# Attention ahead of all experts, and tokens sorted by expert through DRAM in two halves

## The chip, the core and the metric

One core of one Trainium2 chip runs the kernel. The metric is the device time of one execution in microseconds (us). PE is TensorE, DVE is VectorE, ACT is ScalarE, POOL is GpSimd, and SP is SyncE, which here issues transfers.

## What is computed

There are 8 batches of 128 tokens with 128 channels, in fp32:

```python
h = x @ cond_W[category[b]] + cond_b[category[b]]     # a 128x128 matrix for each batch
q, k, v = h @ Wq.T + bq, h @ Wk.T + bk, h @ Wv.T + bv # 16 heads of 8 channels
scores = (q @ Wq_lsr) @ (k @ Wk_lsr).T / sqrt(32)     # per head, causal, softmax
x = x + (softmax(scores) @ v) @ Wo.T + bo
du = zX * lap_channels(x) + zY * lap_tokens(x) + zR * x * (1 - x)
logits = du @ Wg                                      # 8 experts, the best 2 of each token
y_e = (silu(du @ W1[e]) * (du @ W2[e])) @ W3[e]       # hidden layer of 256
out = x + sum over the two best e of gate_e * y_e     # gates: softmax of the two logits
```

## The kernel before

The batches are taken in four pairs. The order of the work is written out by hand for each engine, with semaphores between the engines; every engine works through its own list in order, so a wait holds up all that stands behind it on that list.

**Start.** SP loads x, one 128x128 matrix per batch, and the experts' weights (`gather_weights`, L335, reads a batch's category into a register first). Wq_lsr and Wk_lsr are folded into the projection of k, so that scores are products over the 8 channels of a head. PE turns x, conditions it and projects it in two halves of four batches (`transpose_x`, `condition`, `project_q`, `project_k`, `project_v`, L1052 to L1090).

**Scores** (`scores`, L1091). A group is four heads of one batch, 32 groups in all. Each begins with a product in bf16 that puts the causal mask into PSUM (L1112). The first pair has DVE copy k once per head with all other heads' channels zeroed (`mask_keys`, L700), and scores of four heads are one fp32 product over all 128 channels (L1114). The other pairs have q and k cut into three bf16 parts (`first_part`, `second_part` on ACT, `first_rest`, `third_part` on POOL), which SP writes to DRAM and reads back as stacks of 72 rows (`through_dram`, L341); a head's scores are then one bf16 product (L1119).

**Softmax.** DVE takes the row maxima (`row_max`, L679), ACT the exponentials with their sums (`exps`, L533), PE turns the probabilities (`transpose_probs`, L1124), ACT or DVE copies them out of PSUM, and PE weighs the values with column tiles of 32 (`weigh_values`, L1134). The sums' inverses are turned and multiplied in afterwards, then come the output projection, the reaction and diffusion step (`project_out`, `first_residual`, `laplace_tokens`, `diffuse_channels`, `diffuse_tokens`), the gate's scores and the choice of two experts.

**Experts.** Every pair (256 tokens) passes all eight experts, in 16 slots of half a hidden layer each. A slot has three float32r products for each of u and v (`expert_up`, L1177: du and the weights are split into a high and a low part), a tanh on ACT (L575), two elementwise operations on DVE (`silu` L822, `gate_hidden` L831), and the product with W3 (`expert_down`, L1194). DVE adds the result times the token's gate to an accumulator (`add_expert`, L839); for an expert that wasn't chosen the gate is zero. While pair f passes its slots, the attention of pair f+1 and f+2 is placed between them (`group_at`, L92; `body`, L1294). The last slots of pair 2 and all of pair 3 have nothing between them. ACT, DVE and POOL split w1 and w2 during the first pair's attention (`round_w12`, `w1_rest`, `w2_rest`).

The result of each pair is stored by SP (`store`, L362).

## Time and profile before

| | us |
|---|---|
| median of 3 runs | 172.96 |
| lowest and highest | 172.87, 173.07 |
| the profiled execution | 172.05 |
| its span, first to last instruction | 170.3 |

The profile was taken in one execution of its own. The span is what the trace shows; the execution's own time is 1.75 us longer. Durations in rows are of single instructions; products on PE are pipelined, so what one costs is read from the distance of starts, and not from its duration. "Granted clock" is the share of full speed that TensorE's clock had. A row of groups gives line, engine, operation, output and inputs, shapes and count, then busy us and the mean ns of one, then idle time of the engine before them.

### The profile page before, as it was taken

What the parts mean: (1) busy time and instruction counts of PE and PEld (TensorE: products, weight loads), DVE (VectorE), ACT (ScalarE), POOL (GpSimd) and SP (SyncE); (2) the same over time, 40 slices, a digit from 0 to 9 for tenths busy, and PEclk for the clock granted to TensorE, in tenths of its full rate; (3) what the DMA queues carried; (4) which work ended last, traced back from release to release, by engine and by line L of the source; (5) the groups of instructions that cost most, each with busy time, mean ns of one, the idle gap of its engine ahead of it and who ended that gap; (6) DMA issues with size and microseconds to landing.
All of it is one profiled execution on the core that took longest, in us unless ns stands there. A gap on an engine that the chain in (4) does not pass through costs nothing.

```text
span 170.3 us, 3925 instructions
## 1 busy us (share of the span) xinstructions
PE 153.7 (90%) x1313; PEld 127.9 (75%) x1313; DVE 129.7 (76%) x386; ACT 95.6 (56%) x370; POOL 35.9 (21%) x74
## 2 busy tenths in 40 slices
PE   6997799805997999999999999999999999999982
PEld 6774455403565888888888888888888899989972
DVE  3549987931786777877989677878987779889883
ACT  0306799940487777776658766667567733332320
POOL 7924692292011210003101000050010013010000
PEclk9999999995699999999999999999999999999999
DMA  3779548113321321111101000000100000000001
GB/s 94 200 165 350 149 107 207 79 79 103 83 67 81 131 95 35 67 81 81 52 6 31 2 4 0 0 4 0 33 6 0 2 4 0 0 25 12 0 0 31
DMA packets 11016, 10.49 MB, mean 62 GB/s; under 512 B 1316, under 2 KB 10020, under 8 KB 10564
## 3 DMA queue, kind: packets, MB, share of 16 engines
q1 hardware_dynamic: 9524, 9.70, 18.7%
q10 hardware_dynamic: 1152, 0.43, 1.0%
q0 software_dynamic: 320, 0.12, 0.9%
q8 instruction: 10, 0.16, 0.4%
q14 instruction: 10, 0.08, 0.1%
HBM read 8.15 MB, written 2.10 MB: 60 GB/s over the span
## 4 chain that ended last, share of the span: by engine, by line
PE 73%; DMA 14%; DVE 4%; SPq 3%; ACT 2%; issue 2%; POOL 1%; DVEq 0%; POOLq 0%; ACTq 0%
PE ps_y L1203 17%; DMA stacks<-k_trip 11%; PE ps_uv L1189 10%; PE ps_uv L1190 7%; PE ps_uv L1191 7%; PE ps_t L1131 7%; PE ps_m L1145 5%; PE ps_s L1112 3%; PE ps_s L1119 3%; DMA cond_b_sb<-in_L_cond_b_dram 2%; SPq L348 1%; DMA q_trip<-qk_parts 1%; PE ps_s L1158 1%; ACT probs L543 1%; PE ps_s L1174 1%
## 5 line engine op out<-in xcount | busy, mean ns | idle before, releaser
L543 ACT ACTIVATE probs<-ps_s,neg_max 128x128 f32<-128x128 f32 x128 | 45.2, 371 | 12.1 <-DVE neg_max L681 11.5
L1189 PE MATMUL ps_uv<-duT_hi,w_hi 128*128 128x256 f32 x104 | 34.1, 328 | 0.0
L1203 PE MATMUL ps_y<-w_sb,hidden 128*128 128x128 f32 x208 | 32.8, 281 | 0.3 <-DVE acc L851 0.3
L828 DVE SCALAR_TENSOR_TENSOR silu_u<-tanh_u,ps_uv 128x256 f32<-128x256 f32 x48 | 20.2, 420 | 14.8 <-ACT tanh_u L575 14.1
L575 ACT ACTIVATE tanh_u<-ps_uv 128x256 f32<-128x256 f32 x52 | 20.1, 387 | 16.7 <-PE ps_uv L1191 15.1
L1191 PE MATMUL ps_uv<-duT_hi,w_lo 128*128 128x256 f32 x104 | 29.2, 281 | 0.0
L1190 PE MATMUL ps_uv<-duT_lo,w_hi 128*128 128x256 f32 x104 | 29.2, 280 | 0.0
L1203 PEld LDWEIGHTS ps_y<-w_sb,hidden 128*128 128x128 f32 x208 | 27.3, 191 | 0.7 <-issue 0.5
L543 ACT ACTIVATION_READ_ACCUMULATOR probs<-ps_s,neg_max 128x1 f32 x128 | 27.0, 211 | 0.0
L554 ACT ACTIVATE probsT<-ps_t 128x512 f32<-128x512 f32 x24 | 14.4, 599 | 17.7 <-PE ps_t L1131 17.7
L1189 PEld LDWEIGHTS ps_uv<-duT_hi,w_hi 128*128 128x128 f32 x104 | 19.6, 188 | 3.8 <-issue 3.6
L681 DVE TENSOR_REDUCE neg_max<-ps_s 128x4 f32<-128x512 f32 x32 | 21.8, 682 | 0.2 <-PE ps_s L1114 0.2
L1131 PE MATMUL ps_t<-ident,probs 128*128 128x128 f32 x128 | 20.4, 284 | 1.0 <-ACT probs L543 1.0
L836 DVE TENSOR_TENSOR hidden<-silu_u,ps_uv 128x256 f32<-128x256 f32 x48 | 20.2, 420 | 1.4
L1112 PE MATMUL ps_s<-causal_b,ident_b 128*128 128x512 bf16 x32 | 12.8, 399 | 8.7 <-DMA stacks<-k_trip 6.5
L1190 PEld LDWEIGHTS ps_uv<-duT_lo,w_hi 128*128 128x128 f32 x104 | 19.7, 189 | 0.1
L1191 PEld LDWEIGHTS ps_uv<-duT_hi,w_lo 128*128 128x128 f32 x104 | 19.6, 188 | 0.0
L1131 PEld LDWEIGHTS ps_t<-ident,probs 128*128 128x128 f32 x128 | 15.5, 147 | 4.0 <-issue 2.3
L851 DVE SCALAR_TENSOR_TENSOR acc<-ps_y,gates,acc 128x128 f32<-128x128 f32 x48 | 14.5, 343 | 0.0
L1145 PE MATMUL ps_m<-probsT,v_pad 128*32 128x128 f32 x256 | 14.1, 293 | 0.0
L1112 PEld LDWEIGHTS ps_s<-causal_b,ident_b 128*128 128x128 bf16 x32 | 3.1, 97 | 12.3 <-issue 11.5
L690 DVE COPY probsT<-ps_t 128x512 f32<-128x512 f32 x8 | 5.5, 686 | 8.6 <-PE ps_t L1131 8.6
(180 smaller groups left out, 253.3 us busy)
## 6 DMA issues: line engine op xcount, KB each, us to landing
w_nat<-in_L_ffn_W_dram SPq DMA_DIRECT2D x2, 1024.0 KB, 7.0
stacks<-q_trip SPq DMA_DIRECT2D x3, 576.0 KB
stacks<-k_trip SPq DMA_DIRECT2D x3, 576.0 KB
k_trip<-qk_parts SPq DMA_DIRECT2D x15, 64.0 KB, 3.1
q_trip<-qk_parts SPq DMA_DIRECT2D x9, 64.0 KB, 3.8
x_nat<-in_x_dram SPq DMA_DIRECT2D x2, 256.0 KB, 3.4
out_dram<-result SPq DMA_DIRECT2D x4, 128.0 KB, 1.8
cond_w_sb<-in_L_cond_W_dram SPq DMA_DIRECT2D x6, 64.0 KB, 3.3
```

Source lines behind the costliest of these rows:

```text
L543: last = nc.scalar.activation(probs[:, g % 2, c, :], ps_s[g % 2][:, T * c:T * c + T], ACT.Exp, bias=neg_max[:, g % 2, c:c + 1], accum_out= ...
L575: nc.scalar.activation(tanh_u[:, s % 2, :], uv_bank(f, s)[:, 0:2 * T], ACT.Tanh, scale=0.5)\
L681: nc.vector.tensor_reduce(neg_max[:, g % 2, :], ps_s[g % 2][:, :].rearrange("i (c j) -> i c j", c=QC), AX, ALU.max, negate=True).then_inc( ...
L828: nc.vector.scalar_tensor_tensor(silu_of(f, s), tanh_u[:, s % 2, :], 1.0, uv_bank(f, s)[:, 0:2 * T], ALU.add, ALU.mult).then_inc(silu_done, 1)
L836: nc.vector.tensor_tensor(hidden_of(f, s).rearrange("h b t -> h (b t)"), silu_of(f, s), uv_bank(f, s)[:, 2 * T:4 * T], ALU.mult).then_inc( ...
L1112: mm(ps_s[g % 2][:, :], ident_b[:, :], causal_b[:, :, :], start=True, stop=False, skip_group_check=True)
L1131: last = nc.tensor.transpose(ps_t[:, T * c:T * c + T], probs[:, g % 2, c, :], ident[:, :])
L1145: last = mm(ps_m[32 * c:32 * c + 32, T * b:T * b + T], v_pad[:, QC * b + c, 32 * r:32 * r + 32], probsT[:, g % 2, c, :], start=r == 0, sto ...
L1189: mm(into, w_hi, duT_hi[:, :], start=True, stop=False)
L1190: mm(into, w_hi, duT_lo[:, :], start=False, stop=False)
L1191: last = mm(into, w_lo, duT_hi[:, :], start=False, stop=True)
L1203: last = mm(ps_y[e % 2][:, D * b:D * b + D], hidden_of(f, s)[:, b, :], w3_sb[:, e, c, :], start=c == 0 and b == 0, stop=c == 1, skip_group ...
```

## The change

All attention is done first, in 16 steps of eight heads (half a batch), then come the experts.

- **Scores.** The channels of q and k are put in another order, by columns of Wq and of the folded matrix, so that 32 partitions hold four heads. For each of 4 slots, `k_slot` holds k with all channels but that slot's zeroed (made by DVE and ACT out of PSUM). The scores of four heads are one fp32 product over 32 partitions; two such products, of different partitions and into different PSUM banks, follow each other. The parts, the stacks and their way through DRAM are gone.
- **Softmax.** A step has two maxima of 512 columns, eight exponentials, eight turnings, one copy of 1,024 columns, always by DVE, and eight products with values.
- **Weights.** POOL alone splits w1 and w2.
- **Sorting.** For each half of the batches (512 tokens) there is a buffer in DRAM with a region of 512 rows per expert. DVE makes a 0/1 choice of experts, PE counts by small bf16 products how many tokens with the same expert come before (`positions`), and POOL sends each token's du, its line number and its gate, twice, to its places by indirect transfers of 128 rows of 520 bytes (`send_tokens`). The buffers are zeroed from SBUF by SP beforehand.
- **Tables.** From the counts, DVE and PE make a table of 15 tiles of 128 rows for each half: which expert and which row (`count_tiles`, `pass_tiles`, `write_table`). 15 is the most that can be needed; all 15 are always computed.
- **Tiles.** SP reads a tile's row from the table and loads it; PE turns four tiles at a time, ACT and DVE split them. For each tile PE reads the expert's number into a register, does three float32r products of 512 columns, turns the hidden layer, and does two fp32 products with W3. ACT multiplies by the gate, and POOL sends the 128 rows to their lines in another DRAM buffer (`return_tile`).
- **End.** SP loads a half's lines (512 KB), DVE adds the two of each token to x, and SP stores.
- **Order.** Places of pairs 0 and 1 are found during attention; pair 3's tail and places of pairs 2 and 3 lie between the first half's tiles.

The core of the diff:

```diff
+            def scores(n):
+                b, z = n // 2, n % 2
...
+                if n >= 2:
+                    pe.wait_ge(exp_done, n - 1)
+                for i in range(2):
+                    mm(s_bank(n, i), ident_b[:, :], causal_b[:, :, :], start=True, stop=False, skip_group_check=True)
+                for i in range(2):
+                    tile = slice(32 * (2 * z + i), 32 * (2 * z + i) + 32)
+                    last = mm(s_bank(n, i), qT[tile, b, :], k_slot[tile, b, :, :],
                               start=False, stop=True, skip_group_check=True)
...
+            def send_tokens(p):
+                s = p // 2
+                pool.wait_ge(fill_out, 32)
...
+                pool.wait_ge(placed, p + 1)
+                pool.wait_ge(pay_du, p + 1)
+                pool.wait_ge(pay_gate, p + 1)
                 for b in range(2):
+                    for k in range(TOPK):
+                        pool.indirect_dma_start(
+                            out=sorted_du[s], out_offset=bass.IndirectOffsetOnAxis(
+                                ap=place_i[:, p, 2 * b + k:2 * b + k + 1], axis=0),
+                            in_=pay[:, p, k, b, :], in_offset=None).then_inc(du_out[s], 16)
...
+            def return_tile(t):
+                s = half_of(t)
+                pool.wait_ge(y_cp, t + 1)
+                pool.indirect_dma_start(
+                    out=y_lines[s], out_offset=bass.IndirectOffsetOnAxis(
+                        ap=x_tile(t)[:, D:D + 1].bitcast(I32), axis=0),
+                    in_=y_tile[:, t % 4, :], in_offset=None).then_inc(y_out[s][t % 4], 16)
...
+            def load_tiles(s):
+                sp.wait_ge(table_done, 2 * s + 2)
+                sp.wait_ge(du_out[s], 16 * TOPK * HALF)
+                for t in range(TILES * s, TILES * s + TILES):
+                    row = sp.value_load(row_tab[0:1, s, t - TILES * s:t - TILES * s + 1], min_val=0, max_val=ROWS - T)
+                    sp.dma_start(x_tile(t), sorted_du[s][bass.ds(row, T), :]).then_inc(x_in[group_of(t)], 16)
...
+            def turn_x(g):
+                pe.wait_ge(x_in[g], 16 * size_of(g))
+                if g == 0:
+                    pe.wait_ge(exp_done, STEPS - 1)
...
+                for i in range(size_of(g)):
+                    last = nc.tensor.transpose(x_bank[:, T * i:T * i + T], x_tile(first_tile(g) + i)[:, 0:D], ident[:, :])
...
+            def expert_up(t):
...
+                if t >= 2:
+                    pe.wait_ge(hid_done, t - 1)
+                e = pe.value_load(expert_tab[0:1, s, i:i + 1], min_val=0, max_val=E - 1)
+                w_hi = w12_hi[:, bass.ds(e, 1), :].rearrange("d a n -> d (a n)")
+                w_lo = w12_lo[:, bass.ds(e, 1), :].rearrange("d a n -> d (a n)")
+                mm(uv_bank(t), duT_hi[:, g % 2, j, :], w_hi, start=True, stop=False)
+                mm(uv_bank(t), duT_lo[:, g % 2, j, :], w_hi, start=False, stop=False)
+                mm(uv_bank(t), duT_hi[:, g % 2, j, :], w_lo, start=False, stop=True).then_inc(uv_done, 1)
...
+                if m == STEPS + 1:
+                    turn_x(0)
+                if 2 <= m < STEPS + 2:
+                    transpose_probs(m - 2)
...
+            for t in range(1, 2 * TILES + 2):
+                if t == TILES:
+                    turn_x(GROUPS)
+                if t < 2 * TILES:
+                    experts[t] = expert_up(t)
...
+                if t == 9:
+                    positions(3)
...
+                if t >= 2:
+                    expert_down(t - 2, experts[t - 2])
+                if t - 1 < 2 * TILES:
+                    turn_hidden(t - 1)
```

POOL's list after the start, in the new order:

```diff
+            return_tile(0)
+            return_tile(1)
+            channel_terms(3)
+            for t in range(2, 5):
+                return_tile(t)
+            repeat_du(3)
+            for t in range(5, 7):
+                return_tile(t)
+            carry_gates(3)
+            send_tokens(3)
+            for t in range(7, 2 * TILES):
+                return_tile(t)
```

## Rows read from the trace of the kernel before

**Rows 1.** The page: busy time, share of the span and instructions of each engine.
```profile
PE 153.7 (90%) x1313; PEld 127.9 (75%) x1313; DVE 129.7 (76%) x386; ACT 95.6 (56%) x370; POOL 35.9 (21%) x74
```
**Rows 2.** Stages: length, busy us of PE, PEld, DVE, ACT, POOL, granted clock, DMA share, GB/s.
```profile
33.60:40.10 6.50, 0.00 (x0) 0.01 (x1) 2.08 (x3) 2.31 (x10) 5.39 (x5) 0.87 0.19 76
40.10:46.00 5.90, 5.88 (x46) 3.51 (x47) 2.85 (x7) 1.50 (x8) 0.00 (x0) 0.57 0.41 103
56.50:146.10 89.60, 89.50 (x848) 79.37 (x844) 73.73 (x230) 58.51 (x237) 8.90 (x22) 1.00 0.08 28
```
**Rows 3.** Timeline of PE, one slot of the tail: start, duration, instruction.
```profile
154.24 0.36 PE L1189 MATMUL ps_m<-duT_hi,w_hi 128*128 128x256 f32 x1
...
155.04 0.61 PE L1203 MATMUL ps_y<-w_sb,hidden 128*128 128x128 f32 x4
155.40 0.36 PE L1189 MATMUL ps_uv<-duT_hi,w_hi 128*128 128x256 f32 x1
```
**Rows 4.** Timeline of PE between two pairs: down products, turning, mask, scores.
```profile
85.67 0.60 PE L1131 MATMUL ps_t<-ident,probs 128*128 128x128 f32 x4
86.11 0.38 PE L1112 MATMUL ps_s<-causal_b,ident_b 128*128 128x512 bf16 x1
86.32 0.39 PE L1119 MATMUL ps_s<-stacks 72*128 72x128 bf16 x4
```
**Rows 5.** Timeline of PE around one weighing of values.
```profile
59.91 0.43 PE L1145 MATMUL ps_m<-probsT,v_pad 128*32 128x128 f32 x8
60.27 0.39 PE L1189 MATMUL ps_uv<-duT_hi,w_hi 128*128 128x256 f32 x1
```
**Rows 6.** Timeline of PE around one fp32 score product of the first pair.
```profile
21.14 1.02 PE L1114 MATMUL ps_s<-k_head,qk_all 128*128 128x512 f32 x2
22.00 0.72 PE L1067 MATMUL ps_uv<-xT,cond_w_sb 128*128 128x128 f32 x5
```
**Rows 7.** Timeline of ACT at the first exponentials.
```profile
16.89 0.37 ACT L543 ACTIVATE probs<-ps_s,neg_max 128x128 f32<-128x128 f32 x1 [0.58 <-DVE neg_max L681]
...
17.25 0.36 ACT L543 ACTIVATE probs<-ps_s,neg_max 128x128 f32<-128x128 f32 x1
```
**Rows 8.** Groups of instructions by line and shape, on ACT and DVE.
```profile
L681 DVE TENSOR_REDUCE neg_max<-ps_s 128x4 f32<-128x512 f32 x32 | 21.8, 682 | 0.2 <-PE ps_s L1114 0.2
L828 DVE SCALAR_TENSOR_TENSOR silu_u<-tanh_u,ps_uv 128x256 f32<-128x256 f32 x48 | 20.2, 420 | 14.8 <-ACT tanh_u L575 14.1
...
L575 ACT ACTIVATE tanh_u<-ps_uv 128x256 f32<-128x256 f32 x52 | 20.1, 387 | 16.7 <-PE ps_uv L1191 15.1
...
L690 DVE COPY probsT<-ps_t 128x512 f32<-128x512 f32 x8 | 5.5, 686 | 8.6 <-PE ps_t L1131 8.6
```
**Rows 9.** Timeline of SP's queue: loads at an address that a register holds.
```profile
4.18 0.34 SPq L338 DMA_DIRECT2D cond_w_sb<-in_L_cond_W_dram  x1
...
5.78 3.65 SPq L338 DMA_DIRECT2D cond_w_sb<-in_L_cond_W_dram  x4
```
**Rows 10.** Line 337, a register load: operation, count, ns min/median/max.
```profile
L337 SPq TENSOR_LOAD <-cat_row x6: 267/277/473, 2.0 to 8.4; - x6
L337 SPq FUSED_REGOPS  x6: 152/152/192, 2.5 to 8.7; - x6
```
**Rows 11.** Groups by line and shape, on POOL.
```profile
L482 POOL TENSOR_TENSOR w_lo<-w_nat,w_hi 128x512 fp32r<-128x512 f32 x4 | 5.5, 1373 | 0.8 <-ACT w_hi L616 0.8
...
L410 POOL DMA_DIRECT2D bo_rows<-in_L_attn_bo_dram x1 | 0.6, 557 | 0.0
```
**Rows 12.** Issues of transfers: count, KB each, median us from issue to landing.
```profile
w_nat<-in_L_ffn_W_dram SPq DMA_DIRECT2D x2, 1024.0 KB, 7.0
...
x_nat<-in_x_dram SPq DMA_DIRECT2D x2, 256.0 KB, 3.4
out_dram<-result SPq DMA_DIRECT2D x4, 128.0 KB, 1.8
...
proj_w<-in_L_attn_Wq_dram ACTq DMA_DIRECT2D x1, 64.0 KB, 3.0
...
bo_rows<-in_L_attn_bo_dram POOLq DMA_DIRECT2D x1, 64.0 KB, 3.2
```

More of the change, by code:

```diff
@@ L515, in _ @@
-            for f in range(PAIRS - 2):
-                body(f, True)
-            body(PAIRS - 2, False)
+            add_output_bias(0)
+            split_w12(0)
+            split_w12(1)
+            spread_inverses(0)
+            split_w12(2)
+            add_output_bias(1)
+            spread_inverses(1)
+            channel_terms(0)
+            split_w12(3)
+            spread_inverses(2)
+            repeat_du(0)
+            spread_inverses(3)
+            carry_gates(0)
+            send_tokens(0)
@@ new lines, in slots @@
+            def slots(half):
+                if half:
+                    act.wait_ge(k_low, 2)
+                else:
+                    act.wait_ge(k_mm, 2)
+                batches, bank = (slice(HALF, B), ps_u[:, :]) if half else (slice(2, HALF), ps_t[:, 0:256])
+                for i in (2, 3) if half else range(QC):
+                    last = nc.scalar.activation(k_slot[:, batches, i, :], bank.rearrange("h (b t) -> h b t", t=T),
+                                                ACT.Identity, bias=bk_slot[:, i:i + 1], scale=slot_rows[:, i:i + 1])
+                last.then_inc(k_high, 1)
@@ new lines, in copy_v, with exps @@
+            def copy_v(half):
+                bank = ps_u[:, :] if half else ps_s[1][:, 0:512]
+                act.wait_ge(v_mm, half + 1)
+                act.wait_ge(c_zero, 1)
+                first = HALF * QC * half
+                nc.scalar.activation(
+                    v_pad[:, first:first + HALF * QC, :].rearrange("j n (r x) -> j n r x", x=32 + DH)[:, :, :, 0:DH],
+                    bank.rearrange("j (n r d) -> j n r d", r=QR, d=DH), ACT.Copy).then_inc(v_cp, 1)
+            def exps(n, first, end):
+                b, z = n // 2, n % 2
+                for i in range(first, end):
+                    if i % QC == 0:
+                        act.wait_ge(max_done, 2 * n + i // QC + 1)
+                    if i == 0 and n >= 2:
+                        act.wait_ge(pT_done, n - 1)
+                    h = QC * (i % QC) + 2 * z + i // QC
+                    last = nc.scalar.activation(probs[:, z, i, :], ps_s[z][:, T * i:T * i + T], ACT.Exp,
+                                                bias=neg_max[:, z, i:i + 1], accum_out=row_sum[:, b, h:h + 1])
+                if end == 2 * QC:
+                    last.then_inc(exp_done, 1)
@@ L1045, in _ @@
-            for e in range(E - 2, E):
-                add_expert(PAIRS - 1, e)
+                if m == 2:
+                    slots(1)
+                if m % 4 == 1 and m >= 5:
+                    invert_sums((m - 5) // 2 + 1)
+                if m % 4 == 3 and m >= 7:
+                    first_residual(p)
+                    if p % 2 == 0 and p >= 2:
+                        pass_tiles(p // 2 - 1)
+                if 2 <= m < STEPS + 2:
+                    copy_probsT(m - 2)
+                if m % 4 == 3 and m >= 7 and p % 2 == 0 and p >= 2:
+                    write_table(p // 2 - 1)
@@ L1157, in project_out @@
                 for b in range(2):
[L1158 removed]
+                    last = mm(ps_u[:, D * b:D * b + D], yT[:, b, :], proj_wT[:, 2, :], start=True, stop=True)
                 last.then_inc(o_done, 1)
@@ new lines, in turn_hidden @@
+            def turn_hidden(t):
+                pe.wait_ge(hid_done, t + 1)
+                if t == 0:
+                    pe.wait_ge(exp_done, STEPS)
+                    pe.wait_ge(pT_cp, STEPS)
+                if t >= 2:
+                    pe.wait_ge(turn_cp, t - 1)
+                for c in range(2):
+                    last = nc.tensor.transpose(turn_bank(t)[:, T * c:T * c + T], hidden[:, t % 2, 128 * c:128 * c + 128],
+                                               ident[:, :])
+                last.then_inc(turned, 1)
@@ L1205, in expert_down @@
+            def expert_down(t, e):
+                pe.wait_ge(turn_cp, t + 1)
+                if t:
+                    pe.wait_ge(y_cp, t)
+                for c in range(2):
+                    last = mm(y_bank, hiddenT[:, t % 2, c, :],
+                              w3_sb[:, bass.ds(e, 1), c, :].rearrange("h a d -> h (a d)"), start=c == 0, stop=c == 1)
                 last.then_inc(y_done, 1)
```

1415 lines of the change are left out of this document (688 added, 727 removed).

## The prediction

> **What bounds the kernel now.** I read the page first, then the span cut into stages, then single stretches. The page says that PE is busy for 90% of the span [rows 1]. The stages show that this holds above all in one of them: between 56.5 and 146.1 us PE is busy for 89.5 of 89.6 us [rows 2], because there it does attention and experts in turn. Two stretches before it are poor: 6.5 us in which PE does nothing (it waits for the stacks that go through DRAM), and 5.9 us after it in which the granted clock is 0.57, that is, mostly the lower of its two levels (1.2 and 2.4 GHz) [rows 2]. So there are two things to win: PE's work on experts, and this hole.
>
> What does PE's work cost? Each of 4 pairs of batches passes 16 slots (8 experts, 2 halves of the hidden layer), 64 in all. In the tail, where nothing lies between, a slot takes 1.16 us: 0.80 for six up products of 256 columns, 0.36 for the down products [rows 3]. All slots: 64 x 1.16 = 74 us.
>
> **The sum, part 1: attention.** One new step does 8 heads of a batch; there are 16. PE per step: two masks of 512 columns at 0.21 [rows 4]; eight transposes, 2 x 0.44 [rows 4]; eight value products, 2 x 0.36 [rows 5]. The two scores of 32 rows do not occur in the trace. One full 512-column fp32 product takes 0.86 (start to next start, 21.14 to 22.00) [rows 6]. Two tiles side by side cost 0.86 together, one behind the other 1.72: these are the bounds. I take 0.86, as the only products of part of the array that the trace has overlap: eight records of 128 columns pass in 0.36 [rows 5], where four whole ones take 0.44 [rows 4]. Step: 0.42 + 0.88 + 0.72 + 0.86 = 2.9, and 0.1 for two more changes of tile shape than now, 3.0.
>
> On those changes: the weighing of [rows 5] holds the way into its shape and part of the way out, all within 0.36, so a change is well under 0.2. The Trainium skill ("TensorEngine Tiling (Array Packing)", Key Properties) says that changing the tiling mode, not just the tile, drains the engine, which speaks against this change; at 0.2 for each of two extra changes the sum would be about 5 us longer. No row shows a drain by itself.
>
> The other engines fit beside PE. ACT: an exponential every 0.36 [rows 7], 2.9 per step. DVE: two maxima at 0.68 and one copy of 1,024 columns, which from 0.69 for 512 and 0.42 for 256 I put at 1.2 [rows 8]; 2.6 per step. So three engines lie within 0.4 us of each other. Outside the steps, PE has the second half's projections (four of about 0.86 [rows 6], 3.5 us) and for pairs 0 to 2 the inverses, output, stencil, du, gate scores and positions (by the 0.44 of [rows 4] as the unit, 2.5 each, 7.5). DVE's share of a pair, some 5 us by twelve operations of up to 0.42 [rows 8], goes to the gaps of its steps; if none of it fitted, PE's 7.5 would become up to 15.
>
> The first exponential starts at 16.89 [rows 7]. The start changes little: masked keys go (eight operations of DVE until the second score), slots come in their place, half of them on ACT. I leave it there. The last exponential ends at 16.9 + 16 x 3.0 + 3.5 + 7.5 = 76 us. SP's 24 stores to DRAM and six stack loads are gone, and the hole of 6.5 us and its low clock with them.
>
> Costed at nothing: POOL's zeroing of the fill (5,070 columns) and the whole splitting of w1 and w2, 16 to 20 us by 1.37 for 512 columns [rows 11]: POOL has until the first tile. SP writes 5.2 MB of zeros behind the weights; at the 7.0 us per MB [rows 12] that is 36 us, done by about 55, before the first tokens are sent at about 58. Were it late, POOL's queue would hold the reaction terms of the next pair behind it.
>
> **Part 2: the hand-over.** The places of pair 1 can be known only two steps before attention ends, at about 71. Then POOL sends four times 128 rows. An indirect send isn't in the trace. The nearest row is a plain transfer of 128 rows, 0.56 of POOL's time [rows 11]; that is the lower bound, for an indirect one does the same and reads a list besides; the upper one is the 3.2 in which a plain one has landed altogether [rows 12]. I take X = 1.1, nearer to the plain one, and double since each row's target is read and worked out. Landing takes 3.2 [rows 12]: 71 + 3 x 1.1 + 3.2 = 77.5. Then SP loads tiles at addresses from a table. Four such loads of weights take 3.65 from the first issue, 1.1 apart [rows 9], and a load of 64 KB lands in 3.0 [rows 12]; with the first register load (0.77), 0.8 + 3.3 + 3.0 gives 84.6. Meanwhile PE stands at the turning of the first tiles, with the last probabilities queued behind it. The pause is about 6 us, as long as the one of [rows 2], so PE restarts at the lower clock: turning 0.9, last transposes 1.8, copy 1.2 and split 0.7 on DVE. First product of the experts: 89.2.
>
> On the landings, the Trainium skill ("DMA: Bandwidth & Descriptors", Anatomy of one DMA) gives 2.0 us plus bytes over 436 GB/s, an estimate of 2.2 us for 64 KB; the rows here say 3.0 to 3.2, and five such landings lie on the path, so by the page the sum would be about 5 us shorter. The trace disagrees with it here, and the sum goes by the rows.
>
> **Part 3: 30 tiles.** Their number is fixed at 15 for each half, full or not. PE: 1,536 columns of up products, 0.80, and two down products, 0.36 [rows 3], two transposes, 0.22 [rows 4]; 1.4. New is a register load ahead of each. On SP it takes 0.28 and 0.15 for two of its instructions [rows 10], and 0.77 in all between two issues of 0.34 [rows 9]. Bounds: 1.4, if it always lies under queued products, and 2.2, if PE always stands. The products queued ahead (down and transposes, 0.58) cover most, so 1.6; 48 us. DVE (two of 0.42 and a quarter of 0.7) and ACT (two of about 0.39, one shorter) need about 1.1 [rows 8]. Pair 3's tail lies between the tiles: 4 us of PE.
>
> Then the second half. Its places are known about 2.5 us after tile 9's products; sending 6.5, loading 7.1, turning and splitting 1.9, together 18 us, against six tiles and pair 3's rest, 11.6. A stall of 6 us at tile 15. So the tiles end at 89.2 + 48 + 4 + 6 = 147.2.
>
> **Part 4: the end.** After the last products: three elementwise steps, transposes, copy, down, weighing, 2.9; send and landing 3.7; read of 512 KB between 3.4 for 256 KB and 7.0 for 1 MB [rows 12], I take 4.6, plus 0.4 to issue; four sums of which two count, 0.9; store 1.8 [rows 12] with issue and end, 3. About 15.5: 162.7.
>
> Before, the span was 170.3 in an execution of 172.05; the median of the runs shown is 172.96, 0.91 above it. 162.7 is 7.6 less, so 172.96 - 7.6 = 165.4. **Forecast 165.4 us**, its own band 158 to 173.
>
> **Rivals.**
> *Slower: the two scores run one behind the other.* Place: every one of the 16 steps. Price 0.86 of PE, of which some 0.2 falls into waits; 0.65 x 16 = 10.4, so 176. It decides from 0.47 per step on. For: fp32 products come as two records each, and a tile's second record stands in the queue ahead of the other tile's first. Against: [rows 5].
> *POOL bounds the tiles.* 38 sends and returns at X each, plus 3, exceed the 58 us of part 3 from X = 1.45; at X = 2.0 POOL needs 79, and the two hand-overs 3 x 0.9 more each: 191. For: nothing shows X. Against: the plain one's 0.56.
> *Faster: register loads are hidden.* Tiles of 1.4: 6 us less, of which the wait for the second half takes 1 back; 160.
> *It doesn't do what it says.* The count of tiles is written in, whatever the routing; 16 of 30 would hold all tokens, if each expert's last were full. That is in the sum, so no case of its own.
>
> **Chances.** Forecast 0.48, scores in series 0.22, POOL 0.10, hidden loads 0.20. A measurement of this kernel can tell some 0.2%, 0.35 us. Of the forecast's band a tenth lies at or above the time before: faster 0.43 + 0.20 = 0.63, same 0.03, slower 0.34. The range takes in 160 with shorter sends (X = 0.56 saves about 5 over three places) below and 176 with tiles of 1.75 above; it leaves out the POOL case and the combined ends: 153 to 181.
>
> **What would show it.** Scores of 32 rows whose two groups of records start together, and a step of about 3.0 to 3.7 us. A gap on PE before the first tile with the page's clock at 0.5 after it; a second one near tile 15. Return sends on POOL of about 1.1 with room between them. Register loads on PE's sequencer with idle PE "issue" ahead of the up products. After the last product, some 15 us of chain. I am wrong if steps take over 4 us, if POOL is busy all through the tiles, or if the start moves by more than 3 us.

## The result, and the profile after

The changed kernel takes 191.88 us (median of 4 runs, 189.18 to 196.26) against 172.93 (172.87 to 173.07) for the kernel before on the same chip: ratio 1.096, 95% interval 1.092 to 1.101. The forecast was 165.4, range 153 to 181. So it is slower where faster was forecast, and outside the range. The changed kernel and its variants scatter from run to run by up to 8.5%, with a lower mean granted clock in the changed kernel's longer runs (0.888 at 189.18 us, 0.857 at 196.26), and all ratios leave the disturbed runs out, while the medians hold them.

The profiled execution took 189.18 us with a span of 187.4. From the page: busy time, two groups, and two rows of transfers.

```profile
PE 139.8 (75%) x985; PEld 96.7 (52%) x985; DVE 103.1 (55%) x253; ACT 92.1 (49%) x379; POOL 92.8 (49%) x147
...
L547 POOL DMA_INDIRECT y_lines<-y_tile,fill x30 | 29.4, 982 | 25.8 <-ACT y_tile L693 22.7
...
L539 POOL DMA_INDIRECT sorted_du<-pay,place_i x16 | 15.9, 991 | 7.8 <-issue 6.2
...
fill<-sorted_du SPq DMA_DIRECT2D x30, 65.0 KB, 1.8
...
y_lines<-y_tile,fill POOLq DMA_INDIRECT x30, 2.3
```

PE's busy time fell from 153.7 [rows 1] to 139.8 us, but no engine is now busy for more than 75% of the span: the kernel waits. Where, the stages tell (attention steps, hand-over, first 15 tiles, second 15, end; columns as in [rows 2]).

```profile
23.40:80.90 57.50, 51.22 (x470) 29.76 (x469) 44.51 (x97) 44.02 (x234) 29.32 (x39) 0.97 0.23 92
80.90:95.60 14.70, 4.52 (x38) 3.45 (x35) 4.43 (x8) 1.00 (x3) 3.31 (x9) 0.72 0.20 47
95.60:144.90 49.30, 36.10 (x219) 27.11 (x219) 21.07 (x74) 17.44 (x50) 23.96 (x31) 0.81 0.16 47
144.90:173.90 29.00, 26.02 (x146) 21.16 (x146) 15.04 (x36) 16.79 (x47) 13.83 (x14) 0.93 0.26 77
173.90:187.40 13.50, 1.63 (x10) 1.21 (x10) 2.20 (x6) 1.43 (x5) 2.92 (x3) 0.71 0.26 78
```

Against the forecast's sum: the last exponential ends at 80.9 instead of 76 (+4.9); from there to the first up product 14.7 instead of 13.2 (+1.5); both halves' tiles 78.3 instead of 58 (+20.3); the end 13.5 instead of 15.5 (-2.0). Together +24.7, which is the whole distance of the spans, 187.4 - 162.7. Four fifths of it lie in the tiles, and of those the first 15 take 49.3 us, although a tile that nothing disturbs takes what was forecast (PE's timeline, starts of three tiles' first up product):

```profile
132.98 0.49 PE L1196 MATMUL ps_s<-w_hi,duT_hi 128*128 x1
...
134.56 0.49 PE L1196 MATMUL ps_s<-w_hi,duT_hi 128*128 x1
...
136.21 0.49 PE L1196 MATMUL ps_s<-w_hi,duT_hi 128*128 x1
```

1.58 and 1.65 us. The rest is time in which PE stands (49.30 less 36.10, 13.2 us), the tails' own work, and work at the lower clock. One of the two largest holes lies behind tile 7 (PE's timeline; in brackets the idle time before an instruction and what ended it):

```profile
113.49 0.48 PE L1196 MATMUL ps_s<-w_hi,duT_hi 128*128 x1
...
118.34 0.69 PE L1127 MATMUL ps_u<-ident,pay 128*128 128x128 f32 x2 [3.91 <-DVE pay L806]
118.82 1.06 PE L1218 MATMUL ps_t<-w_sb,hiddenT 128*128 x4
...
121.06 1.02 PE L1133 MATMUL ps_u<-w_gate_sb,duT 128*128 128x8 f32 x4 [0.75 <-ACT duT L655]
121.93 0.78 PE L1196 MATMUL ps_s<-w_hi,duT_hi 128*128 x1
```

From tile 7 to tile 8 it is 8.44 us. PE waits 3.91 to turn pair 3's du, and works on at the lower clock afterwards: the four records of a tile's down products take 1.06 instead of 0.61 us. Why du is late stands on POOL's timeline:

```profile
105.99 0.35 POOL L526 TENSOR_SCALAR pay<-gap_t 128x2 f32<-128x2 f32 x2 [20.52 <-ACT gap_t L662]
107.15 1.05 POOL L539 DMA_INDIRECT sorted_du<-pay,place_i  x1 [0.81 <-POOL pay L526]
...
113.58 0.96 POOL L547 DMA_INDIRECT y_lines<-y_tile,fill  x1 [0.30 <-issue]
114.54 0.20 POOL L503 COPY x<-x 128x4 f32<-128x4 f32 x1
...
116.15 0.67 POOL L515 TENSOR_TENSOR react_x<-react,x 128x256 f32<-128x256 f32 x1
```

It is read from the bottom up. Pair 3's reaction terms (2.3 us) stand behind pair 2's four sends and two returns (7.4 us). Pair 2's sends stand behind its gates, and POOL had waited for those for 20.5 us. On PE's list pair 2's gate scores come after the first tiles' turning and up product, and that turning waited for DRAM, with the first up product six microseconds behind it (PE's timeline):

```profile
84.82 0.44 PE L1127 MATMUL ps_u<-ident,pay 128*128 128x128 f32 x2 [2.69 <-DVE pay L806]
89.69 1.12 PE L1179 MATMUL ps_s<-ident,fill 128*128 128x128 f32 x4 [4.43 <-DMA fill<-sorted_du]
90.60 1.91 PE L1084 MATMUL ps_t<-ident,probs 128*128 128x128 f32 x8
95.58 0.79 PE L1196 MATMUL ps_s<-w_hi,duT_hi 128*128 x1 [3.06 <-issue]
```

So while everyone waits for pair 0's and 1's rows, work that was ready stands behind the wait, and has to be done later between tiles. The same pattern is in the attention (POOL's timeline): pair 0's sends, which nobody needs before 76 us, hold pair 1's reaction terms from 57.99 to 62.96, and the score pairs of two steps, 3.68 apart just before (60.45 to 64.13), are 6.97 apart next (64.13 to 71.10).

```profile
57.99 1.12 POOL L539 DMA_INDIRECT sorted_du<-pay,place_i  x1 [1.27 <-issue]
59.41 1.00 POOL L539 DMA_INDIRECT sorted_du<-pay,place_i  x1 [0.30 <-issue]
...
62.96 0.20 POOL L503 COPY x<-x 128x4 f32<-128x4 f32 x1
...
64.57 0.67 POOL L515 TENSOR_TENSOR react_x<-react,x 128x256 f32<-128x256 f32 x1
```

PE's timeline there:

```profile
64.13 1.13 PE L1072 MATMUL ps_s<-k_slot,qT 32*128 32x512 f32 x4
66.73 0.65 PE L1127 MATMUL ps_u<-ident,pay 128*128 128x128 f32 x2 [1.47 <-DVE pay L806]
67.17 1.92 PE L1084 MATMUL ps_t<-ident,probs 128*128 128x128 f32 x8
...
71.10 1.13 PE L1072 MATMUL ps_s<-k_slot,qT 32*128 32x512 f32 x4
```

Behind the wait PE works at the lower clock here too: the granted clock is 0.61 from 66.7 to 71.1 us, and eight transposes take 1.92 instead of 1.04.

A hole of 8.65 us from tile 14 to 15 (2.85 of it for the second half's rows) and three turnings in the second half, which come too late by 0.7 to 1.0 each, make up most of the rest.

### The profile page after: what moved, and what is told of

Its sections match the earlier page's. It is cut to its first block, busy times and chain, and to the rows that moved or that the text cites. A ratio compares the mean times of both kernels' runs of the same rounds, so it can differ in the third digit from the quotient of the medians.

```text
span 187.4 us, 3573 instructions
## 1 busy us (share of the span) xinstructions
PE 139.8 (75%) x985; PEld 96.7 (52%) x985; DVE 103.1 (55%) x253; ACT 92.1 (49%) x379; POOL 92.8 (49%) x147
## 4 chain that ended last, share of the span: by engine, by line
PE 36%; issue 24%; POOL 14%; DMA 8%; ACT 6%; DVE 6%; SPq 3%; POOLq 0%; DVEq 0%; ACTq 0%
POOL sorted_du L539 8%; PE ps_t L1218 5%; PE ps_s L1072 5%; PE ps_t L1084 4%; ACT probs L640 4%; PE ps_s L1196 3%; PE ps_s L1069 2%; PE ps_s L1197 2%; PE ps_s L1198 2%; PE ps_m L1098 2%; POOL y_lines L547 2%; DMA w_nat<-y_lines 2%; DMA x_nat<-in_x_dram 2%; DVE du_part L799 1%; POOL react L508 1%
## 5 line engine op out<-in xcount | busy, mean ns | idle before, releaser
L547 POOL DMA_INDIRECT y_lines<-y_tile,fill x30 | 29.4, 982 | 25.8 <-ACT y_tile L693 22.7
L875 DVE SCALAR_TENSOR_TENSOR silu_u<-tanh_u,ps_s 128x256 f32<-128x256 f32 x30 | 12.6, 419 | 26.7 <-ACT tanh_u L677 26.7
L757 DVE COPY probsT<-ps_t 128x1024 f32<-128x1024 f32 x16 | 19.5, 1217 | 12.9 <-PE ps_t L1084 12.8
L677 ACT ACTIVATE tanh_u<-ps_s 128x256 f32<-128x256 f32 x30 | 11.6, 385 | 27.6 <-PE ps_s L1198 27.4
L1196 PE MATMUL ps_s<-w_hi,duT_hi 128*128 x30 | 16.6, 554 | 9.1 <-issue 7.1
L1218 PEld LDWEIGHTS ps_t<-w_sb,hiddenT 128*128 128x128 f32 x120 | 18.8, 206 | 6.3 <-issue 4.3
L1218 PE MATMUL ps_t<-w_sb,hiddenT 128*128 x120 | 20.5, 297 | 1.9 <-ACT hiddenT L684 1.9
L539 POOL DMA_INDIRECT sorted_du<-pay,place_i x16 | 15.9, 991 | 7.8 <-issue 6.2
L1072 PE MATMUL ps_s<-k_slot,qT 32*128 32x512 f32 x64 | 18.0, 640 | 0.0
L1196 PEld LDWEIGHTS ps_s<-w_hi,duT_hi 128*128 128x128 f32 x30 | 6.5, 216 | 13.2 <-issue 13.0
L1197 PE MATMUL ps_s<-w_hi,duT_lo 128*128 x30 | 13.3, 442 | 0.0
L1198 PE MATMUL ps_s<-w_lo,duT_hi 128*128 x30 | 13.0, 433 | 0.0
```

The source lines that it names most:

```text
L539: pool.indirect_dma_start(out=sorted_du[s], out_offset=bass.IndirectOffsetOnAxis(ap=place_i[:, p, 2 * b + k:2 * b + k + 1], axis=0), in_=p ...
L547: pool.indirect_dma_start(out=y_lines[s], out_offset=bass.IndirectOffsetOnAxis(ap=x_tile(t)[:, D:D + 1].bitcast(I32), axis=0), in_=y_tile[ ...
L757: nc.vector.tensor_copy(probsT[:, n % 2, :, :], ps_t[:, :].rearrange("j (c i) -> j c i", c=2 * QC))\
L1072: last = mm(s_bank(n, i), qT[tile, b, :], k_slot[tile, b, :, :], start=False, stop=True, skip_group_check=True)
L1196: mm(uv_bank(t), duT_hi[:, g % 2, j, :], w_hi, start=True, stop=False)
L1197: mm(uv_bank(t), duT_lo[:, g % 2, j, :], w_hi, start=False, stop=False)
```

## The experiments

**The theory:** the same instructions in the order of these lists make chains of waits, POOL's list first of all. **The rivals:** the tile's own work (the register loads), the low clock after each pause, POOL's transfers as a bound, the trip through DRAM, and the prediction's own rival of scores that run in series.

**POOL's list alone** (e1_terms_first).

```diff
             carry_gates(0)
-            send_tokens(0)
             for p in range(1, PAIRS - 1):
                 channel_terms(p)
+                if p == 1:
+                    send_tokens(0)
...
                 carry_gates(p)
-                send_tokens(p)
+                if p == 1:
+                    send_tokens(1)
             return_tile(0)
             return_tile(1)
             channel_terms(3)
+            send_tokens(2)
```

> POOL's list alone is changed: the sends of pair 0 behind the reaction terms of pair 1, and those of pair 2 behind returns 0 and 1 and the reaction terms of pair 3. Theory (the order of the lists makes the waits): the stall between 57 and 66 us goes (about -3 us, last exponential at 77 to 78 instead of 80.9), and transposing pair 3's du before tile 8 waits 4 sends (5.1 us) less, so tile 8's up product comes 3 to 5 us sooner after tile 7's; in all 181 to 186 us against the 191.9 of the changed kernel. Rival (the sends are POOL time that has to be paid somewhere in the first half): the attention gains, but the returns come 5 us later and the tiles take it back, 187 to 190 us. Rival (the clock alone): no stall moves the time by more than 2 us, 190 to 193.

183.89 us (181.30 to 188.75), ratio to the kernel before 1.055 (1.047 to 1.063), by the ratios 7.2 us below the changed kernel. Both stalls shrink by the amounts given: the last exponential ends at 78.2 instead of 80.9, and tile 8 comes 4.55 instead of 8.44 us after tile 7. POOL's timeline:

```profile
61.08 0.69 POOL L515 TENSOR_TENSOR react_x<-react,x 128x256 f32<-128x256 f32 x1
61.92 1.11 POOL L539 DMA_INDIRECT sorted_du<-pay,place_i  x1 [0.16 <-issue]
```

The terms now end at 61.8 instead of 65.2. The sends are not paid for later: from the first to the last up product it is 71.7 us instead of 76.7. So POOL isn't the bound here.

**No register loads on PE** (e2_static_expert).

```diff
-                e = pe.value_load(expert_tab[0:1, s, i:i + 1], min_val=0, max_val=E - 1)
+                e = t % E
```

> TensorE reads no expert number: tile t takes expert t mod 8 as a constant in the program, so that the register load (about 0.47 us by its rows) and its wait are gone for each of the 30 tiles; the rest stays, and the output is not the reference's, since the tiles take wrong experts. Theory (the order of the lists): the undisturbed period of 1.63 us falls by 0.1 to 0.3 us at most, the waits for pair 2's and pair 3's tail stay, 185 to 190 us. Rival (the register loads make the tiles slow): each of 30 tiles is 0.47 us or more shorter, 14 us, 176 to 179 us.

184.2 us (183.21 to 186.20), ratio 1.065 (1.059 to 1.071). By the ratios that is 5.4 us below the changed kernel, just under the theory's 185 and far from the rival's 179. The undisturbed period goes from 1.63 to 1.42 (PE's timeline), the 0.2 that the theory allows.

```profile
127.93 0.48 PE L1196 MATMUL ps_s<-w_hi,duT_hi 128*128 128x512 f32 x1
...
129.35 0.50 PE L1196 MATMUL ps_s<-w_hi,duT_hi 128*128 128x512 f32 x1
...
130.75 0.48 PE L1196 MATMUL ps_s<-w_hi,duT_hi 128*128 128x512 f32 x1
```

The two profiled spans differ by 5.9 us. Of these 3.0 lie from the first up product to the last (73.7 us instead of 76.7); 2.9 lie ahead of them, in the attention and the hand-over, which the edit doesn't touch, and their cause isn't shown. The register loads are a small cost, and not the loss.

**The clock** (e3_keep_warm). `keep_warm(n, where)` turns the identity n times into `where`.

```diff
+                    keep_warm(24, x_bank[:, 0:128])
                     turn_x(0)
...
+                    keep_warm(16, x_bank[:, 0:128])
                     turn_x(GROUPS)
...
+                    keep_warm(18, ps_m[:, 0:128])
                     transpose_du(3)
```

> TensorE transposes the identity into an idle bank where it would stand still: 24 times before the first tiles are turned, 18 times before pair 3's du is transposed, 16 times before the second half's first tiles are turned. No wait is taken away. Rival (the clock makes the loss): the granted clock stays at 1.0 in 90 to 104, 119 to 125 and 141 to 149 us, where about 17 us of TensorE's work ran at half rate, and 7 to 9 us of it come back, 182 to 185 us. Theory (the order of the lists): the serial waits between the engines stay and the clock gives back 2 to 5 us, 187 to 190 us.

187.6 us (185.51 to 193.67), ratio 1.083 (1.075 to 1.090): by the ratios 2.4 us below the changed kernel, within what the theory expected. But the clock was raised only half-way. Stages of the changed kernel:

```profile
90.00:104.00 14.00, 10.52 (x65) 7.41 (x64) 4.75 (x17) 2.13 (x5) 0.00 (x0) 0.50 0.23 53
119.00:125.00 6.00, 5.25 (x22) 4.53 (x21) 1.58 (x7) 1.90 (x6) 2.67 (x4) 0.51 0.10 33
```

The same stages of this one, and the one before them:

```profile
85.00:90.00 5.00, 4.66 (x28) 4.42 (x27) 0.00 (x0) 0.38 (x1) 0.35 (x2) 0.69 0.23 53
90.00:104.00 14.00, 10.61 (x79) 7.57 (x78) 6.27 (x22) 3.55 (x10) 0.20 (x2) 0.76 0.23 54
119.00:125.00 6.00, 5.46 (x37) 4.50 (x38) 3.72 (x20) 1.88 (x6) 1.87 (x2) 0.73 0.09 29
```

The first transposes stand behind a pause: PE had stood for 2.67 us when it turned pair 2's du at 84.71, just ahead of them, and from 84 to 85 the clock was already 0.83. So the clock has a share in the loss; how large it would be with a clock that never falls, this run doesn't tell.

**All four lists in another order** (e4_tail_early). No instruction is added or taken away. The core of the edit on PE's list:

```diff
-                if m == STEPS + 1:
-                    turn_x(0)
+            pe.wait_ge(invT_cp, 4)
+            positions(2)
+            turn_x(0)
+            pe.wait_ge(place_mul, 3)
+            project_out(3)
+            pe.wait_ge(lo_done, 4)
+            experts[0] = expert_up(0)
+            laplace_tokens(3)
...
-                if t == 7:
+                if t == 1:
                     transpose_du(3)
-                if t == 9:
+                if t == 3:
                     positions(3)
```

and on POOL's, beside the edit of the first experiment:

```diff
+            channel_terms(3)
+            send_tokens(2)
             return_tile(0)
+            repeat_du(3)
             return_tile(1)
-            channel_terms(3)
```

> All four lists are put in another order, with the same instructions: pair 2's tail (du, gate scores, ranks, positions) and pair 3's output projection and Laplacian lie in the wait for the sorted tiles, pair 3's gate scores behind tile 1 and its positions behind tile 3 (before: behind tiles 7 and 9), and POOL takes the reaction terms of a pair before the sends of the pair ahead of it. Theory (the order of the lists): the first up product stays at 94 to 97 us, tiles 0 to 14 take 28 to 34 us instead of 49.3, the second half's tiles are there when tile 15 is due, 170 to 176 us. Rival (the trip through DRAM and the tile's own work are the loss): the waits only move, 185 to 192 us. Rival (POOL bounds the first half with 23 transfers of 1.27 us and its terms): tiles 0 to 14 take 36 to 40 us, 178 to 183 us.

171.95 us (170.94 to 176.92), ratio 0.994 (0.987 to 1.001), level with the kernel before: by the ratios 17.7 us less by order alone, of a loss of 16.7. Part of that is the clock: PE's busy time in windows of 1 us, times the share of the clock that it lacked, comes to 12.4 us in the changed kernel and 8.5 here, so some 4 us by this estimate; how much of it follows from the order isn't shown, as the clock fell at times where the lists don't differ. Hand-over, first and second 15 tiles:

```profile
80.00:92.90 12.90, 7.04 (x84) 5.19 (x82) 6.77 (x23) 1.47 (x5) 5.28 (x16) 0.84 0.21 49
92.90:130.20 37.30, 31.12 (x172) 24.41 (x172) 18.90 (x59) 17.17 (x48) 21.66 (x25) 0.83 0.27 71
130.20:157.60 27.40, 24.39 (x146) 19.62 (x146) 15.04 (x36) 16.64 (x47) 13.40 (x14) 1.00 0.24 71
```

The first 15 tiles fall from 49.3 to 37.3. That is more than the 34 at most that was expected, and in the band of the POOL rival (36 to 40), though its time of 178 to 183 is not. POOL waits 4.5 and 2.5 us for weighed tiles ahead of its first two returns, and with the same transfers the stage takes 33.5 us in e5_turn_earlier and 31.6 in e8_hoist, so POOL doesn't bound it; it isn't far from that, for from 109.1 to 124.0 transfer follows transfer. What is left lies where pair 3's tail now stands, 14.8 us from the up product of tile 1 to that of tile 5 instead of some 6.5, with the clock at 0.50 in 90 to 100. PE turns the first tiles without any wait for DRAM (timeline of all engines):

```profile
88.71 0.19 PE L1150 MATMUL ps_u<-chosen_b,before_b 128*128 128x32 bf16 x1
...
88.74 1.09 PE L1175 MATMUL ps_s<-ident,fill 128*128 128x128 f32 x4
```

The trip through DRAM is now covered by pair 2's tail, which fills PE's 7.0 us of the hand-over, 4.5 before.

**Turning sooner** (e5_turn_earlier). Groups are turned three tiles ahead of their first up product instead of two (the second half's first group three instead of one), with eight buffers for weighed tiles.

```diff
-                    if t == (first_tile(g) - 2 if g != GROUPS else first_tile(g) - 1):
+                    if t == first_tile(g) - 3:
                         round_x(g)
```

> The lists of e4_tail_early, and each group of four tiles is turned three tiles ahead of its first up product instead of two (the second half's first group three ahead instead of one), with eight buffers for the weighed tiles instead of four. Theory (order of the lists, here the turn that comes too late): the seven stalls of 0.7 to 0.9 us ahead of a group's first up product and the 4.3 us of tile 15 go, 6 to 8 us in all, 164 to 166 us against the 172.0 of e4_tail_early. Rival (POOL's returns at 1.27 us and the tile's own chain set the pace, the stall only moves): 169 to 172 us.

167.27 us (166.58 to 170.19), ratio 0.969 (0.963 to 0.975). From tile 14 to 15 it is 1.86 us instead of 4.33, and the second half takes 26.1 instead of 27.4. By the ratios the gain is 4.4, less than the 6 to 8 expected: with the stalls gone, periods settle at 1.4 to 2.0 in turn, the register loads among them. The run holds two edits, and what the buffers give by themselves isn't shown.

**Identity transposes on these lists, 23 of them in PE's waits** (e7_warm).

```diff
+                    keep_warm(10, x_bank[:, 0:128])
                     transpose_du(2)
...
+            keep_warm(3, x_bank[:, 0:128])
             pe.wait_ge(invT_cp, 4)
...
+            keep_warm(8, ps_m[:, 0:128])
             pe.wait_ge(lo_done, 4)
...
+                    keep_warm(2, ps_m[:, 0:128])
                     transpose_du(3)
```

> e5_turn_earlier with 23 transposes of the identity in TensorE's waits between 82 and 97 us. In e4_tail_early the clock was 0.50 in 90 to 100 and 0.71 in 100 to 110. Theory (the low clock is what is left of the loss in the first tiles): it is at 0.9 or more there, and 3 to 5 us come back against e5_turn_earlier. Rival (the tiles there wait for the pair's du, not for TensorE): less than 1.5 us.

167.76 us (167.56 to 169.22), ratio 0.974 (0.967 to 0.980): nothing won. The clock is 1.00 from 90 to 100, but 0.66 from 85 to 90 and 0.50 from 105 to 110: the slow stretch moves on. From the first up product to the last it is 58.2 us, against 57.9 without the transposes: where the clock is up, PE still waits for pair 3's tail, and tile 2 comes 4.83 us after tile 1, against 5.09 without.

**Reading the expert's number sooner** (e8_hoist).

```diff
                 mm(uv_bank(t), duT_hi[:, g % 2, j, :], w_lo, start=False, stop=True).then_inc(uv_done, 1)
+                if t + 1 < 2 * TILES:
+                    load_expert(t + 1)
```

> e5_turn_earlier with the expert number of a tile read right behind the up product of the tile ahead of it, instead of right ahead of its own. With constants the period was 1.42 against 1.63 us. Theory (the register load costs only where TensorE's queue meets it with nothing ahead of it): the period falls towards 1.4 to 1.5 us, 3 to 5 us less than e5_turn_earlier. Rival (the queue stands for the 0.47 us wherever the load lies): within 1 us of e5_turn_earlier.

163.62 us (161.98 to 166.20); beside it on the same chip the kernel before took 171.84 to 173.15, so every run is below every run of it. Stages: hand-over, both halves, end:

```profile
78.20:90.40 12.20, 7.19 (x84) 5.04 (x82) 6.78 (x23) 1.46 (x4) 4.33 (x14) 0.84 0.20 46
90.40:122.00 31.60, 28.37 (x171) 22.35 (x172) 18.23 (x58) 16.52 (x46) 20.64 (x25) 0.90 0.27 72
122.00:146.50 24.50, 24.05 (x149) 18.79 (x147) 15.67 (x38) 17.11 (x48) 15.56 (x17) 1.00 0.33 96
```

In the second half PE is busy for 24.05 of 24.5 us. From tile 15 to 29 the mean period is 1.64 us, turning included, against 1.75 in the experiment on turning. From the first up product to the last it is 54.6 us against 57.9: 3.3 of the 4.3 us by which the two spans differ.

**Both together** (e9_warm_hoist). The two edits above on the lists of the turning experiment.

```diff
+            load_expert(0)
...
+            keep_warm(8, ps_m[:, 0:128])
             pe.wait_ge(lo_done, 4)
-            experts[0] = expert_up(0)
+            expert_up(0)
```

> Both of e7_warm and e8_hoist on the lists of e5_turn_earlier. If both gains are real and in different places they add up: 6 to 9 us less than e5_turn_earlier, 156 to 160 us, which is below the 173 us of the kernel before by over 7 per cent. If the returns on POOL bound the tiles then (30 transfers of 1.27 us and 4 sends, 43 us from the first tile on), not under 160 us.

167.37 us (163.93 to 172.71): they don't add up. With the transposes there is nothing to win; the scatter is too wide to say that they cost anything, and the tiles take the same (54.3 us from the first up product to the last, 54.6 without).

**Scores that can't run side by side** (e10_scores_apart). On the lists of the sooner register loads, the second tile's mask is put between the two score products.

```diff
                 for i in range(2):
                     mm(s_bank(n, i), ident_b[:, :], causal_b[:, :, :], start=True, stop=False, skip_group_check=True)
-                for i in range(2):
                     tile = slice(32 * (2 * z + i), 32 * (2 * z + i) + 32)
```

> On the lists of e8_hoist, the second score tile's mask stands between the two score products of 32 rows, so that one cannot run beside the other; the instructions are the same. In the changed kernel the pair takes 1.06 us by its rows. Theory (the two run side by side there): each of the 16 steps gains 0.6 to 0.7 us of TensorE, the step goes from 3.2 to some 3.8 us, 8 to 11 us more than e8_hoist. Rival (they run one behind the other anyway, the prediction's second way): no difference over 1 us.

181.7 us (181.06 to 190.83), ratio 1.048 (1.045 to 1.050): some 19 us more, 181.06 to 182.11 in four of five runs against 161.98 and 162.33 in the two shortest without the edit. PE's timeline of one step here:

```profile
64.53 1.12 PE L1068 MATMUL ps_s<-k_slot,qT 32*128 32x512 f32 x2 [0.20 <-issue]
65.58 0.39 PE L1066 MATMUL ps_s<-causal_b,ident_b 128*128 128x512 bf16 x1
65.90 1.12 PE L1068 MATMUL ps_s<-k_slot,qT 32*128 32x512 f32 x2
66.95 0.44 PE L1102 MATMUL ps_u<-ident,inv_rep 128*128 128x128 f32 x2
```

and of one in the changed kernel:

```profile
33.14 1.13 PE L1072 MATMUL ps_s<-k_slot,qT 32*128 32x512 f32 x4
34.20 1.09 PE L1084 MATMUL ps_t<-ident,probs 128*128 128x128 f32 x8
```

One product alone takes 1.05 us to the next start (two records), and two together 1.06 (four records). So in the changed kernel they run wholly side by side, and the prediction's first rival is out: apart, a bare step takes 4.35 us (38.81 to 43.16) instead of 3.19, and 16 x 1.16 = 18.6 is about what was measured. The expectation of 8 to 11 had counted 0.86 for one.

**Pair 3's du two tiles later** (e11_pair3_later). PE's list; those of VectorE, ScalarE and POOL move alike.

```diff
-                if t == 1:
+                if t == 3:
                     transpose_du(3)
-                if t == 3:
+                if t == 5:
                     positions(3)
```

> e8_hoist with pair 3's du taken off the tiles' way: DiffuseE of pair 3 on VectorE two tiles later, its transpose and gate scores behind tile 3 instead of 1, its positions behind tile 5 instead of 3. Theory (TensorE waits for a chain through three engines only where its list asks for it too early): the 4.8 us between the up products of tiles 1 and 2 fall to about 2.5, the waits of tiles 3 to 5 shrink, 2 to 4 us less than e8_hoist, and tile 15's rows are still there in time. Rival (the waits move along with the list): within 1 us of e8_hoist.

168.52 us (166.21 to 170.33), ratio 0.967 (0.960 to 0.974): longer than without the edit. From tile 1 to 2 it is 1.82 us instead of 4.81, but now 4.69 from tile 3 to 4 and 4.18 from 12 to 13, where PE waits 1.78 for the second half's rows. From the first up product to the last it is 57.1 us instead of 54.6. So the waits moved along, as the rival has it, and a new one came with them. The first up product comes 3.7 us later as well; that lies ahead of the edit, in a run whose clock was 0.53 from 28 to 31 and 0.51 from 52 to 55.

**Pair 0's sends back in front** (e12_sends_first).

```diff
+            send_tokens(0)
             for p in range(1, PAIRS - 1):
                 channel_terms(p)
-                if p == 1:
-                    send_tokens(0)
```

> e8_hoist with pair 0's sends put back ahead of pair 1's reaction terms on POOL, as in the changed kernel, and nothing else. Theory (the four sends of 1.27 us hold the terms that VectorE and then TensorE wait for): the stall comes back around 58 to 66 us, the last exponential moves from 77.5 to about 80.5, and the time is 2.5 to 3.5 us longer than e8_hoist. Rival (the attention is bound by TensorE's steps and absorbs it): under 1 us.

168.12 us (165.81 to 172.43), ratio 0.963 (0.958 to 0.968), 4.5 us more by the medians. The sign is the theory's, but the size isn't clean: in the profiled run the clock was 0.51 from 50 to 60 us, before the first send (61.85), and the last exponential ended at 84.7. The first experiment shows this stall better.

**Pair 2's terms ahead of pair 1's sends** (e13_terms2_first). POOL's edit; pair 3's du and gate scores then stand ahead of the first up products.

```diff
                 channel_terms(p)
-                if p == 1:
-                    send_tokens(0)
+                send_tokens(p - 1)
...
                 carry_gates(p)
-                if p == 1:
-                    send_tokens(1)
             channel_terms(3)
+            repeat_du(3)
             send_tokens(2)
```

> e8_hoist with the rule of the first run applied once more: POOL takes pair 2's reaction terms ahead of pair 1's sends, so that pair 2's du is there when its transposes are due (in e4_tail_early TensorE waited for it until 85.7 us), and pair 3's terms, du and gate scores then lie ahead of the first tiles instead of between tiles 1 and 3. The loads of the sorted rows start some 2.3 us later (the terms' time on POOL). Theory (a short producer ahead of a long one, order of the lists): the 4.8 us between the up products of tiles 1 and 2 fall to under 2.5, the first up product stays within 2 us of 90.4, 159 to 162 us. Rival (the trip through DRAM ends the wait for the tiles, so the 2.3 us are lost there and no tile gains): 164 to 167 us.

167.27 us (160.96 to 174.57, 6 runs), ratio 0.939 (0.932 to 0.946). Its two shortest runs, 160.96 and 162.69, stand beside 161.98 and 162.33, the two shortest of e8_hoist: no difference. In the profiled run (167.99 us, its first exponential 4.3 us later than in e8_hoist) both theories hold and nearly cancel: from tile 1 to 2 it is 2.56 instead of 4.81 us, and from the first up product to the last 51.3 instead of 54.6; but from the last exponential to the first up product it is 14.3 instead of 12.2, about the time that pair 2's terms take ahead of the sends.

## Why the prediction was wrong

**The step that failed** is "Pair 3's tail lies between the tiles: 4 us of PE". It priced the tail by PE's work. But the tail is a chain over four engines with a wait at each joint, and on POOL it stands behind six transfers of 1.27 us (0.97 and a gap of 0.30). Behind tile 7 alone it cost 8.44 - 1.6 = 6.8 us. Besides, the prediction counted only pair 3. Pair 2's tail was put into the attention, though the list has its gate scores behind the first tile's up product and its positions behind tile 1's. In place of the 4 us, the first 14 periods took 40.6 us, 18.2 more than 14 x 1.6; by an estimate from the granted clock some 7 of these are PE's work at the lower clock behind the pauses (7.98 us of work at 0.50 from 95.6 to 104, 5.91 at 0.51 from 118 to 125). Another order alone gave back 17.7 us, all of the loss against the kernel before. None of the signs that the prediction named for being wrong came (steps over 4 us, POOL busy all through the tiles, another start): it had none for a chain of waits.

**POOL as a bound** was weighed for all 30 tiles at once: 38 transfers against 58 us, so no bound under X = 1.45. X came to 1.27, against the 1.1 taken. For the stage as a whole this held, and the first experiment agrees with it. But 23 of the transfers lie in the first half, with pair 3's 2.3 us of reaction terms: 23 x 1.27 + 2.3 = 31.5 us, more than the 28 that PE was given there. What mattered was who stood behind which transfer.

**Attention**, 4.9 us late: a bare step takes 3.19 (33.14 less 29.95) instead of 3.0, 16 x 0.19 = 3.0. The score pair is 1.06 instead of 0.86; the other parts with the changes of shape came to 2.13, as forecast. The stall at 64 us adds 2.6 by the first experiment's timeline (6.97 against 4.36 without it), of which 1.5 is PE's work at the lower clock behind the wait (4.37 us from the turning of du to the next scores, against 2.85). Side by side was right. Whether the 0.20 belongs to the score pair itself or to the change of shape behind it, no run tells apart.

**Hand-over**: 14.7 us against 13.2, and the low clock after it came as forecast (0.50). That it lasts long is right; that nothing useful stood in it was the list's doing. In the better order it is 12.2 to 12.9 with pair 2's tail in it.

**Tiles**: 1.63 undisturbed against 1.6. The registers' rival (1.4) is the period with constants (1.42). Reading sooner gets about half of that (1.64 against 1.75, turning included).

**The second half's stall**, forecast 6, was 7.0 (8.65 less 1.65). **The end** was 13.5 against 15.5: the returns land in 2.3 instead of 3.2, and a read of 512 KB in 4.0 instead of 4.6. The Trainium skill ("DMA: Bandwidth & Descriptors", Anatomy of one DMA) gives its fixed cost for transfers that GpSimd issues; its estimate of 2.2 was nearer for the returns than the rows taken, and the sends landed in 2.3 to 3.6. Tile loads of 65 KB, which SP issues, land in 1.8, not 3.0, so the sum was too long there as well.

**The clock**: half-rate stretches are part of the loss. 10.5, 5.3 and 5.1 us of PE's work in 90 to 104, 119 to 125 and 141 to 149 ran at 0.50 to 0.57, and 4.4 in 66.7 to 71.1 at 0.61, so at most some 12 us could come back at full clock. Part of it left with the pauses: the same estimate is 8.5 us in e4_tail_early and 4.4 in e8_hoist. Transposes in the waits brought 2.4 us once and nothing the second time.

The sum comes near where the lists don't interfere: in e8_hoist tiles and hand-over come about as forecast (first half 31.6 us against 34, second 24.5 against 24, span 160.5 against 162.7). That is in part luck. This version also turns groups and reads registers sooner and has more buffers, none of which the prediction had, and its attention is 2.2 us longer than forecast, the rest shorter; with order alone the span was 171.2. The sum priced work and transfers, and not the lists.

## What to carry to other kernels

When engines work through fixed lists, write down for each moved step who stands behind it on its own engine and who waits for that; a step's cost is the wait of that chain, and not its work. A long item that nobody needs yet (here four sends, 5.1 us) belongs behind the short one that another engine waits for, and a wait for DRAM belongs behind all work that is already ready. Check a bound stage by stage: an engine with time to spare over 30 tiles can lack it in the first 15.

## What the runs showed of the hardware that was not expected

- A fp32 product of 512 columns over 32 partitions takes 1.05 us alone to the start of the next product, which has another shape, more than 0.86 over all 128 without such a change [rows 6]; two of different partitions also take 1.06 together.
- An indirect transfer of 128 rows holds POOL for 0.96 to 1.21 us (median 0.97 for rows of 520 and of 512 bytes alike). Ahead of the next transfer POOL does nothing for 0.30, while a copy follows at once (62.96 and 114.54 in the changed kernel).
- The granted clock fell to its lower level behind waits of PE as short as 1.47 us (66.7 in the changed kernel) and 1.30 (e12_sends_first, at 49.82, 0.51 from 50 to 60 with PE busy for 9.77 of 10). In e8_hoist the list is the same up to there, PE is busy for 9.80 of the same 10 us, and the clock is 1.00. What decides between the two stays open. In e3_keep_warm it was 0.69 from 85 to 90 with PE busy with transposes for 4.66 of 5, behind 2.67 us in which PE stood.
- A register load on PE (0.30, 0.15 and 0.02 by its three instructions) costs a tile 0.2 us ahead of its use (1.63 against 1.42 with constants), and about half of that behind the product before.
